# One tile of every fourth group picked by columns, in a graph attention layer

### What is the reference?

```python
Q_h = (x @ Wq + bq).reshape(N, H, D)
K_h = (x @ Wk + bk).reshape(N, H, D)
V_h = (x @ Wv + bv).reshape(N, H, D)
E = (edge_attr @ We + be).reshape(-1, H, D)
score = K_h[src_idx] * Q_h[dst_idx] / sqrt(D) * E
score = exp(clip(score.sum(-1, keepdims=True), -5.0, 5.0))
wV = segment_sum(V_h[src_idx] * score, dst_idx, num_segments=N)
Z = segment_sum(score, dst_idx, num_segments=N)
x = layernorm(x + (wV / (Z + 1e-06)).reshape(N, H * D))
```

### What was edited?

Instead of five whole groups, one tile (the last) of every fourth group from group 12 to 192 is picked by columns, 46 tiles in all. From group 2 to 185 ScalarE copies 24 columns a group and VectorE 8, so that four groups pick one tile. The node numbers are 16 bits wide, and the column addresses are computed ahead, while another instruction runs: on ScalarE between the two instructions of the pick weights, which are split for this. The picked columns are kept in eight places instead of two. Nine groups are early instead of eight; GpSimd waits for the stored table only inside its path; SyncE's streamed path is the last of its branches. The core of the diff:

```diff
-EARLY = 8
+EARLY = 9
...
-COLS_ACT, COLS_DVE = 8, 8
-LOCALS, LOCAL_FIRST, LOCAL_SETTLE, LOCAL_LEAD = 5, 8, 6, 10
-LOCAL_ROUNDS = GROUP // (COLS_ACT + COLS_DVE)
-PRODUCTS_AT = [LOCAL_FIRST + (i + 1) * LOCAL_ROUNDS + LOCAL_SETTLE for i in range(LOCALS)]
+COLS_ACT, COLS_DVE = 24, 8
+PICK_ROUNDS = P // (COLS_ACT + COLS_DVE)
+LOCAL_T = GROUP_TILES - 1
+PICK_FIRST, LOCAL_SETTLE, LOCAL_LEAD, STAGED = 2, 3, 3, 8
+LOCALS = (GROUPS - 2 - PICK_FIRST - PICK_ROUNDS - LOCAL_SETTLE - LOCAL_LEAD) // PICK_ROUNDS + 1
+PRODUCTS_AT = [PICK_FIRST + (i + 1) * PICK_ROUNDS + LOCAL_SETTLE for i in range(LOCALS)]
...
-    return GROUP_TILES * (group - sum(g < group for g in LOCAL))
-
-
-def local_round(group):
-
-    local, round_ = divmod(group - LOCAL_FIRST, LOCAL_ROUNDS)
+    return GROUP_TILES * group - sum(g < group for g in LOCAL)
+
+
+def gathered_tiles(group):
+
+    return tiles_of(group) - (group in LOCAL)
+
+
+def pick_round(group):
+
+    local, round_ = divmod(group - PICK_FIRST, PICK_ROUNDS)
     return (local, round_) if 0 <= local < LOCALS else (None, None)
 
 
 def product_at(group):
 
-    return [(i, *divmod(group - at, 2)) for i, at in enumerate(PRODUCTS_AT) if 0 <= group - at < 2 * GROUP_TILES]
+    return [(i, group - at) for i, at in enumerate(PRODUCTS_AT) if 0 <= group - at < 2]
 
 
...
-        src_row = sb("src_row", [LOCALS, GROUP], I32)
+        src_row = sb("src_row", [LOCALS, P], U16)
 
 
         node_stage = sb("node_stage", [P, RING_TILES, KVQ], F32)
...
-        def columns_of(engine, local, first, n):
-            return nc.values_load_multi_w_load_instructions(
+        def columns_of(eng, engine, local, first, n):
+
+            nodes = nc.values_load_multi_w_load_instructions(
                 src_row[local:local + 1, first:first + n], engines=[engine], min_val=0, max_val=N_NODES - 1,
                 skip_runtime_bounds_check_because=NODES)[1]
+            columns = [x_t[:, bass.ds(node, 1)] for node in nodes]
+            for column in columns:
+                eng.lower_ap(column)
+            return columns
+
+        def staged(local, first):
+
+            at = (local % STAGED) * P + first
+            return early_t[:].rearrange("p b e -> p (b e)")[:, at:at + 1]
 
...
-            by_path(sp, path, windowed, general)
+            with sp.If(path == GENERAL):
+                general()
+            with sp.Else():
+                with sp.If(path == WINDOWED):
+                    windowed(False)
+                with sp.Else():
+                    windowed(True)
 
 
...
+            def gather_early(groups):
+                for group in groups:
+                    for t in range(GROUP_TILES):
+                        room_for(group * GROUP_TILES + t)
+                        gather(kv[:, group, t, 0:DIM], x_rows, group, t, landing_of(group, t))
+
             pool.wait_ge(l_src_early, 16)
-            for group in range(EARLY):
-                for t in range(GROUP_TILES):
-                    room_for(group * GROUP_TILES + t)
-                    gather(kv[:, group, t, 0:DIM], x_rows, group, t, landing_of(group, t))
+            gather_early(range(EARLY - 1))
+            path = path_of(pool)
+            gather_early(range(EARLY - 1, EARLY))
             pool.wait_ge(l_src, 16)
-            all_tables_stored(pool)
-            path = path_of(pool)
 
             def windowed(streamed):
+                all_tables_stored(pool)
                 for group in range(EARLY, GROUPS):
-                    if group in LOCAL:
-                        continue
                     slot = group % KV_RING
                     if group >= KV_RING:
                         pool.wait_ge(e_msg, group - KV_RING + 1)
-                    for t in range(tiles_of(group)):
+                    for t in range(gathered_tiles(group)):
                         room_for(gathered_before(group) + t)
                         gather(kv[:, slot, t, :], kv_table, group, t, landing_of(group, t))
 
...
-            def copy_columns(group):
-
-                local, round_ = local_round(group)
+            def columns(group):
+
+                local, round_ = pick_round(group)
+                if local is None:
+                    return []
+                return columns_of(act, mybir.EngineType.Activation, local, round_ * COLS_ACT, COLS_ACT)
+
+            def copy_columns(group, picked):
+
+                local, round_ = pick_round(group)
                 if local is None:
                     return
-                if local >= 2 and round_ == 0:
-                    act.wait_ge(n_kv, 2 * GROUP_TILES * (local - 1))
-                first = round_ * COLS_ACT
-                for i, node in enumerate(columns_of(mybir.EngineType.Activation, local, first, COLS_ACT)):
-                    last = nc.scalar.copy(early_t[:, local % 2, first + i:first + i + 1], x_t[:, bass.ds(node, 1)])
+                if local >= STAGED and round_ == 0:
+                    act.wait_ge(n_kv, 2 * (local - STAGED + 1))
+                for i, column in enumerate(picked):
+                    last = nc.scalar.copy(staged(local, round_ * COLS_ACT + i), column)
                 last.then_inc(c_cols_act, 1)
 
-            def make_pick_t(group):
-
+            def distances(group):
 
                 n = tiles_of(group) * P
-                slot, b = group % REL_RING, group % 2
+                slot = group % REL_RING
                 act.wait_ge(e_rel[slot], 16 * (group // REL_RING + 1))
                 if group >= 3:
                     act.wait_ge(e_q, group - 2)
-                nc.scalar.activation(distance[:, b, 0:n], rel_bc[:, slot, 0:n], ACT.Abs,
+                nc.scalar.activation(distance[:, group % 2, 0:n], rel_bc[:, slot, 0:n], ACT.Abs,
                                      bias=neg_part[0:WINDOW, :]).then_inc(e_dist, 1)
+
+            def make_pick_t(group):
+
+
+                n = tiles_of(group) * P
                 act.wait_ge(e_dist, group + 1)
-                nc.scalar.activation(pick_t[0:WINDOW, group % 3, 0:n], distance[:, b, 0:n], ACT.Relu,
+                nc.scalar.activation(pick_t[0:WINDOW, group % 3, 0:n], distance[:, group % 2, 0:n], ACT.Relu,
                                      bias=1.0, scale=-1.0).then_inc(e_pt, 1)
 
...
                 act.wait_ge(l_src_row, 16)
+                distances(0)
                 make_pick_t(0)
                 for group in range(TURNED + 1):
+                    distances(group + 1)
                     make_pick_t(group + 1)
                     copy_features(group)
                 for group in range(GROUPS + ADDED - TURNED):
                     if group + TURNED + 2 < GROUPS:
+                        distances(group + TURNED + 2)
+                    picked = columns(group)
+                    if group + TURNED + 2 < GROUPS:
                         make_pick_t(group + TURNED + 2)
                     if group + TURNED + 1 < GROUPS:
                         copy_features(group + TURNED + 1)
+                    copy_columns(group, picked)
                     if group < GROUPS:
                         exponentials(group)
-                    copy_columns(group)
...
                 if group in LOCAL:
-                    dve.wait_ge(n_kv, 2 * GROUP_TILES * (LOCAL.index(group) + 1))
-                else:
-                    for t in range(n):
-                        dve.wait_ge(*landed(gathered_before(group) + t))
+                    dve.wait_ge(n_kv, 2 * (LOCAL.index(group) + 1))
+                for t in range(gathered_tiles(group)):
+                    dve.wait_ge(*landed(gathered_before(group) + t))
                 if group < EARLY:
                     dve.wait_ge(x_kv, 2 * group + 2)
                 dve.wait_ge(e_turn, group + 1)
-                for local, t, half in product_at(group):
-                    at = LOCAL[local] % KV_RING
-                    if t == half == 0:
+                for local, half in product_at(group):
+                    if half == 0 and LOCAL[local] >= KV_RING:
                         dve.wait_ge(e_msg, LOCAL[local] - KV_RING + 1)
-                    nc.vector.tensor_copy(kv[:, at, t, half * DIM:(half + 1) * DIM], local_of(group)).then_inc(n_kv, 1)
+                    nc.vector.tensor_copy(kv[:, LOCAL[local] % KV_RING, LOCAL_T, half * DIM:(half + 1) * DIM],
+                                          local_of(group)).then_inc(n_kv, 1)
...
+                    picked = columns(group)
                     if WEIGHED <= group < GROUPS + WEIGHED:
                         weigh_v(group - WEIGHED)
                     if TURNED <= group < GROUPS + TURNED:
                         clip(group - TURNED)
                     if group >= ADDED:
                         accumulate(group - ADDED)
-                    copy_columns(group)
+                    copy_columns(group, picked)
...
-            def local_product(group, local, t, half):
-
-                if t == half == 0:
-                    pe.wait_ge(c_cols_act, LOCAL_ROUNDS * (local + 1))
```

(37 more changed lines are left out.)

### What does the profiler show before the change?

The page is one execution under the profiler, slowest core; times in us unless marked ns, Lnnn a source line. Parts: engine busy times, 40 slices in busy tenths (PEclk is TensorE's granted clock), DMA queues, the critical chain, the costliest instruction groups (busy, mean ns, idle before and its releaser), DMA issues.

```text
span 981.8 us, 19068 instructions
## 1 busy us (share of the span) xinstructions
PE 737.2 (75%) x3455; PEld 418.4 (43%) x3455; DVE 754.6 (77%) x2903; ACT 586.8 (60%) x2374; POOL 724.5 (74%) x770
## 2 busy tenths in 40 slices
PE   5989877876767776767867777877778778776963
PEld 4755444443434333434433344434344444443533
DVE  4459999987778877779778778878778887565765
ACT  3476777765557665557655655756557676544622
POOL 6677777777777777777777777777777777777772
PEclk9999999999999899997998988998879797989885
DMA  9998555655555555555654555655555555555431
GB/s 223 325 237 205 158 154 158 162 151 141 141 143 151 143 152 150 144 139 137 172 142 131 153 142 150 172 143 141 151 138 156 152 166 144 158 150 151 118 84 48
DMA packets 123535, 151.61 MB, mean 154 GB/s; under 512 B 57490, under 2 KB 91476, under 8 KB 123406
## 3 DMA queue, kind: packets, MB, share of 16 engines
q0 software_dynamic: 36048, 73.31, 29.1%
q1 hardware_dynamic: 87088, 76.15, 27.5%
q10 hardware_dynamic: 272, 0.86, 0.3%
HBM read 140.25 MB, written 9.98 MB: 153 GB/s over the span
## 4 chain that ended last, share of the span: by engine, by line
POOL 52%; issue 30%; DMA 8%; DVE 5%; SPq 1%; PE 1%; DVEq 1%; ACT 0%; POOLq 0%
POOL kv L552 52%; DMA kv<-kv_table,src_idx 6%; DMA q_table<-node_stage 1%; DVE ps_last L839 1%; DVE node_stage L806 1%; DMA w_all<-biases_in 1%; DVE kq L832 1%; DVE node_stage L853 1%; SPq L445 1%; DVE early_t L950 0%; SPq L444 0%; DVE stats L902 0%; PE ps_eq L1060 0%; DVEq L401 0%; ACT node_stage L616 0%
## 5 line engine op out<-in xcount | busy, mean ns | idle before, releaser
L552 POOL DMA_INDIRECT kv<-kv_table,src_idx x730 | 692.2, 948 | 226.7 <-issue 219.4
L668 ACT ACTIVATE ps_last<-clipped 128x32 f32<-128x32 f32 x196 | 39.4, 201 | 291.1 <-DVE clipped L846 285.5
L1109 PE MATMUL ps_eq<-ea,w_all 128*96 128x512 f32 (+1 forms) x262 | 150.5, 658 | 69.1 <-DVE qe_t L814 67.5
L950 DVE COPY early_t<-x_t 97x1 f32 x1280 | 153.5, 154 | 50.7 <-issue 50.7
L1116 PE MATMUL ps_eq<-pick_t,q_win 128*96 128x512 f32 (+1 forms) x262 | 156.6, 683 | 32.0 <-ACT e_t L663 30.4
L643 ACT COPY early_t<-x_t 97x1 f32 x1280 | 136.2, 187 | 52.2 <-issue 52.1
L654 ACT ACTIVATE distance<-rel_bc,neg_part 80x512 bf16<-80x512 bf16 x196 | 139.9, 714 | 0.8 <-issue 0.8
L657 ACT ACTIVATE pick_t<-distance 80x512 f32<-80x512 bf16 x196 | 123.2, 629 | 6.2
L1151 PE MATMUL ps_qe_seg<-node_stage 128*104 128x80 f32 x784 | 97.0, 272 | 30.3 <-DVE acc_t L868 15.4
L1151 PE MATMUL ps_last<-node_stage 128*104 128x80 f32 x780 | 95.5, 269 | 29.9 <-DVE acc_t L868 20.8
L839 DVE TENSOR_REDUCE ps_last<-kq 128x32 f32<-128x384 f32 x196 | 107.4, 548 | 0.1
(11 more groups left out here) (97 smaller groups left out, 785.4 us busy)
## 6 DMA issues: line engine op xcount, KB each, us to landing
ea<-ea_t_in SPq DMA_DIRECT2D x196, 192.0 KB, 2.7
rel_bc<-rel_rows_dram SPq DMA_DIRECT2D x196, 80.0 KB
kv<-kv_table,src_idx POOLq DMA_INDIRECT x730
q_win<-q_table SPq DMA_DIRECT2D x196, 30.0 KB
kv_table<-node_stage SPq DMA_DIRECT2D x5, 576.0 KB, 5.8
x_t<-x_t_in SPq DMA_DIRECT2D x5, 480.0 KB, 12.8
node_stage<-x_rows_in SPq DMA_DIRECT2D x11, 192.0 KB, 3.8
out<-node_stage SPq DMA_DIRECT2D x11, 192.0 KB, 3.2
```

The costliest lines, as they stand in the source:

```text
L552: pool.indirect_dma_start(rows[0:n, :], None, table, bass.IndirectOffsetOnAxis(ap=src_idx[0:n, tile:tile + 1], axis=0)).then_inc(semaphore ...
L950: last = nc.vector.tensor_copy(early_t[:, local % 2, first + i:first + i + 1], x_t[:, bass.ds(node, 1)])
L1109: nc.tensor.matmul(ps_eq[2 * group % 3][0:DIM, 0:n], w_e, ea[:, slot, 0:n], start=True, stop=True).then_inc(e_e, 1)
```

### How long did it take before?

| | |
|---|---|
| time, median of 3 runs | 984.44 us (983.84 to 984.52) |
| the profiled execution, its span | 983.68 us, 981.8 us |
| GpSimd busy | 724.5 us, 74% |
| VectorE busy | 754.6 us, 77% |
| ScalarE busy | 586.8 us, 60% |
| TensorE busy | 737.2 us, 75% |
| the chain that ended last | GpSimd 52%, issue 30%, DMA 8%, VectorE 5% |

### Faster or slower?

The edit cost 75.0% of the run time.

The changed kernel takes 1723.14 us (median of 8 runs, 1720.45 to 1724.55) against 984.48 us before on the same chip: 1.7498 times as long, 95% interval 1.7479 to 1.7517. That is slower by 739 us.

A forecast was written before the change was run, and what follows sets the result against it. The prediction took GpSimd's gathers to set the pace, with ScalarE nearly meeting it: 984.4 - 37.6 + 1.5 = about 948 us, plus 8 us for trailing arithmetic, gave 956 us, range 944 to 1010.

The forecast's parts named there:

- Fewer gathers are worth 37.6 us, and the floor is about 948 us: GpSimd's queue: 30 fewer table gathers at 1.25 us each save 37.6 us, leaving about 948 us with the tail unchanged.
- The four added early gathers fit into GpSimd's pause of 4.51 us: GpSimd's start: four added gathers cost 5 us but fit the pause before the first table gather at 50.42 us.
- the 1.5 us set aside for it: GpSimd's start: the first table gather begins perhaps 1.5 us later because of the four added early gathers.
- ScalarE without exposed address work needs 4.35 us a group: ScalarE, per group: about 2.1 us without columns plus 2.25 us for 24 columns, against GpSimd's new pace of 4.7 us.
- Whatever address work is not hidden under the distance instruction, 0 to 0.6 us: ScalarE, per group: exposed column address work adds an estimated 0 to 0.6 us to the 4.35 us.
- The arithmetic cannot catch up early and may trail the gathers, 8 us: Arithmetic behind the gathers: picking now begins at group 2, so it may trail; 8 us added to the forecast.
- The strongest way to slower: ScalarE: address work stays exposed, 5.0 us a group becomes the limit, about 1034 us; chance of slower overall 0.27.
- VectorE keeps its eight columns and stays under ScalarE and GpSimd: VectorE, per group: its column count stays at eight, so its time stays below both other engines' paces.

### Why was the prediction wrong?

The main cause of the 739 us is the width of the node numbers. ScalarE's load of 24 16-bit numbers into its sequencer's registers takes 5.18 us a group, and the second instruction of the pick weights stands behind it. With the same numbers 32 bits wide, all else as changed, the load takes 1.51 us, and the kernel 1040.2 us instead of 1723.1 us. In the kernel before, 16-bit numbers alone made 982.0 us into 1048.8 us. The second cause is that the column addresses are computed ahead, in one block, between the two instructions of the pick weights (the distance and the weights): with 32-bit numbers and each address just ahead of its copy the kernel took 943.1 us (one run), so the block costs 97 us there.

- *Fewer gathers are worth 37.6 us, and the floor is about 948 us: right.* With both costs taken away the rest of the change gave 943.1 us (one run) against 982.0 us for the kernel before on that chip, 38.9 us less. Each gather still took 948 ns.
- *The four added early gathers fit into GpSimd's pause of 4.51 us: right.* The first table gather started at 50.55 us instead of 50.42 us; the 1.5 us set aside for it were not needed.
- *ScalarE without exposed address work needs 4.35 us a group: right.* With both costs removed a group without output work took 4.23 us, under the 4.7 us of the gathers. The 24 copies take 2.32 us in one row.
- *Whatever address work is not hidden under the distance instruction, 0 to 0.6 us: this step failed.* It measured 8.55 - 4.23 = 4.32 us. Restoring the width alone took the group from 8.55 to 4.91 us, 3.64 us less; restoring the place of the addresses alone took 0.83 us off it. So at the old width the term would have been 4.91 - 4.23 = 0.68 us, just above its bound: what the sum had at nothing, without a reason, is the 16-bit width. No working is given for the 0 to 0.6 us; the address work was read from the idle gap ahead of eight columns in the trace before, 0.32 us. That gap is only what shows of a register load of 0.55 us, and it says nothing on numbers of another width, for which the kernel before had no row. The load's own rows were in that trace: 547 ns for eight numbers, by which 24 would take some 1.6 us at the old width, an estimate.
- *The arithmetic cannot catch up early and may trail the gathers, 8 us: it trailed, at no cost.* With both costs removed the chain of waits lay mostly on ScalarE up to about 660 us and mostly on the gathers after that, but the gathers from the table were held up nowhere: they started 1.25 us apart, and no step was longer than 1.57 us.
- *The strongest way to slower was exposed address work on ScalarE: right in kind, and too small.* It was priced at 5.0 us a group, 1034 us in all. With 32-bit numbers and all else as changed only the block of addresses is exposed, which is that case: 4.91 us a group and 1040.2 us. The width came on top.
- *VectorE keeps its eight columns and stays under ScalarE and GpSimd: VectorE did stay off the path, but the width was left out here too.* Its load went from 0.60 to 1.86 us, and VectorE stood idle for 1.4 to 1.7 us a group behind it. That was off the path while ScalarE took 8.55 us: VectorE still waited 2.5 us a group for ScalarE's feature copies. In the kernel before, where ScalarE copies eight columns, the same width reached the path through VectorE: 1048.8 us instead of 982.0 us.

The sizes add up. ScalarE's column copies lie between 86.8 and 1681.8 us in the changed kernel and between 78.1 and 889.3 us with both costs removed (start of the first and the last copy): 1595 against 811 us, a difference of 784 us, where the times differ by 780 us.

TensorE's granted clock fell too, from 0.912 to 0.706 of full speed as a mean, and its 512-column matmuls on the pick weights went from 683 to 982 ns. That is not the cause: ScalarE's long wait is on its own registers, and TensorE itself waited 630 us for ScalarE's feature copies ahead of these matmuls (424 and 207 us by output). With the numbers 32 bits wide and nothing else changed back, the clock was 0.92 again.

Left open: what in a 16-bit register load is slow. Whether every number pays or only those that don't start on four bytes wasn't tried.

### What carries over to other kernels?

Price the register work of an engine by its own rows in the trace, not by the idle gaps or busy times, which leave it out: a load's time by the number of values, then how much of it other instructions hide. A narrower type that saves bytes can cost time where a sequencer reads it; here half the bytes cost 3.4 times the load. Here, work moved ahead in one block was hidden only as far as the instruction above it lasted (one of eight address instructions, at 32 bits), while the same work put between small copies cost nothing: 24 copies took 2.32 us either way.

### What did the runs show of the hardware?

- A register load took longer for more numbers, and longer for 16-bit than for 32-bit numbers. On ScalarE 8 and 24 32-bit numbers took 547 and 1506 ns, about 60 ns for each further number; 8 and 24 16-bit numbers 1720 and 5181 ns, about 216 ns for each further one. On VectorE 8 took 0.60 us as 32-bit and 1.83 to 1.86 us as 16-bit numbers.
- On ScalarE an address instruction for one column took 37 ns, one for three columns 74 ns with 30 ns between them, so three at once take about 35 ns a column. They still made the kernel slower, by 97 us at 32 bits and 143 us at 16 bits (one run each of the kernels without them), because they moved from between the copies, where 24 copies took 2.32 us with or without them, to a place where the engine stood idle.
